# Batch 1's sums of x, their roundings and rests spread over groups 20 to 41 instead of groups 2 to 7

## The chip, the cores and the metric

The kernel runs on one core of one Trainium2 chip. The metric is the device time of one execution in microseconds (us); lower is better. The engines are TensorE (PE, with its weight loads shown as PEld), VectorE (DVE), ScalarE (ACT), GpSimd (POOL) and SyncE (SP, which issues nearly all DMAs). Each runs its own list of instructions in the order written, and they wait for one another by semaphores.

## What is computed

Two layers on x of 2 batches x 1024 tokens x 256 features, in float32. The first is a mixture of 8 experts and a shared one, all of them computed for every token; the second is a pooling by an attention over the tokens. Cut to what matters:

```
g = einsum('bsd,edf->ebsf', x, Wg)            # 8 experts, F = 1024, and a shared one (Sg, Su, Sd)
u = einsum('bsd,edf->ebsf', x, Wu)
expert_outs = einsum('ebsf,efd->ebsd', silu(g) * u, Wd)
x = x + (1 - sg) * einsum('be,ebsd->bsd', probs, expert_outs) + sg * shared
x = x + pooled(x)                             # the second layer
```

## The kernel before

**Groups.** A group is one batch and one of 72 uses (9 experts x 8 tiles of 128 hidden columns). Groups 0 to 71 are batch 0, groups 72 to 143 batch 1. Tokens are on the free axis, in two halves of 512; `xT[b, k, half]` holds the features `k*128..` of them.

**Seven products instead of eight.** Gate and up together are a 2 x 2 block product (2 halves of the tokens, 2 halves of the features, gate and up). The kernel computes it with seven products of sums of blocks, numbered 1 to 7. For x these are four sums (numbers 5, 7, 6 and 3, written by `combine_x`) and three plain blocks (1, 2 and 4). Each operand is used as a rounded part and the rest that the rounding left: `round_x` (ScalarE) writes the rounded part `xs_hi`, `rest_x` (VectorE) subtracts it and writes `xs_lo`. `three_pass` makes each product out of three matmuls (hi x hi, lo x hi, hi x lo). The seven operands of x are made once per batch. Those of batch 0 are needed at once; those of batch 1 are first read by group 72 (`product` waits for `xs_split` when the group is the first of its batch).

**One group on TensorE** (groups 2 to 71): product 4 of group i (`p4`, on `e_ps`), product 1 of group i+1 (`gate_start`, on `g_ps`), product 5 of group i (`p5`, on `v_ps`), the down product of half 0 of group i-2 (6 matmuls on `acc`), product 2 of group i+1 (`gate_end`, on `g_ps`), product 3 of group i (`p3`, on `v_ps`), products 7 and 6 of group i+1 (`p7` on `e_ps`, `p6` on `v_ps`), and the down product of half 1 of group i-2 (6 on `acc`). These are 33 matmuls of 128 x 128 by 512. In the views a product of x is three rows, L1567, L1568 and L1569.

**What TensorE waits for in a group.** `gate_end(i+1)` waits for ScalarE's `seed(i+1)` (L875, a copy of product 1 into the bank of the up sums). `p5(i)` waits for `keep_v(i)` (L893, `v_part`). `p3(i)` waits for VectorE's `second_up(i)` (L1220). The weights are prepared three groups ahead.

**One group on ScalarE**: `seed(i+1)` L875, silu of the second half L899, silu of the first L881, `round_h` of half 1 (L905), `keep_p7` L887, `round_h` of half 0 (L905), `keep_v(i+1)` L893, `round_w` of group i+3's weights L847, then the `round_x` of the group if any (L836), then `round_td` (L862, odd groups) or `round_d` (L857, even groups): the roundings of the down weights.

**One group on VectorE**: `second_gate` L1215, `second_up` L1220, `hidden_second` L1247, `rest_w` L1178, `hidden_first` L1266, two `rest_h` L1290, and at the end of the group the `combine_x` and `rest_x` of the group if any (L1150 to L1160, L1167).

**GpSimd** makes the sums of the gate and up weights in even groups (L567, L569, L570, after their DMA) and, in odd groups, after ScalarE's L857, the rests and sums of the down weights (L587, L607, L601, L602, L603).

Which group has which of batch 1's pieces is written out in three dictionaries: `ROUND_X1` in ScalarE's list, `COMBINE_X1` and `REST_X1` in VectorE's. Batch 1's sums go to buffers of their own (`s_tmp`), and the blocks are read from `xT`.

Of the kernel before, what the change touches and what calls it, by code (L numbers as in the profile page):

```python
# [32 lines left out]
def cond_resid_kernel(nc, x, fside, shared_gate, prompt_type, Wg, Wu, Wd, Sg, Su, Sd, W1, b1, v, out):  # L33
    B, S, D = x.shape
    E, _, F = Wg.shape
    A = W1.shape[1]
    KD = D // P
# [44 lines left out]
    with ExitStack() as ctx:  # L82
# [334 lines left out]
        CONST_STEPS = 1 + 2 * NT + 2 + 4 + 2 + 1 + 3 + 1 + 1 + 1 + 1 + 6 + 3 + 3 + B * (2 + 4 + 6 + 3)  # L417

        SQ = {5: 0, 7: 1, 6: 2, 3: 3}

        BLOCK = {1: (0, 0), 2: (0, 1), 4: (1, 1)}
        ROUNDED = ((1, 2, 4, 7, 6, 5, 3), (1, 2, 7, 6, 4, 5, 3))
        COPIED = (1, 4, 2)

        def sum_of(b, q):

            if b == 0:
                return {7: acc[0][1], 5: v_ps[1], 6: acc[0][0], 3: acc[1][0]}[q][:]
            return s_tmp[SQ[q]][:]

        def x_source(b, q):
            if q in SQ:
                return sum_of(b, q)
            t, k = BLOCK[q]
            return xT[:, b, k, t * BANK:(t + 1) * BANK] if b else acc[k][t][:]
# [380 lines left out]
        def _(act):  # L816
# [13 lines left out]
            def round_x(b, q):  # L830

                if q in SQ:
                    act.wait_ge(s_done[b], SQ[q] + 1)
                elif b == 0:
                    act.wait_ge(xT_done, BLOCK[q][0] * KD + BLOCK[q][1] + 1)
                nc.scalar.activation(xs_hi[b][:, XQ[q], :], x_source(b, q), ACT.Copy).then_inc(xs_hi_done[b], 1)  # L836

            def round_w(n):

                act.wait_ge(t_step, 3 * (n // PAIR + 2 if n >= PAIR else n + 1))  # L840
                if n >= WR:
                    act.wait_ge(p_done[3], n - WR + 1)
                    act.wait_ge(wq_stored[n % WR], n // WR * 16)
                s, j = n // PAIR % RAWS, n % PAIR

                part = slice(2 if n == 1 else 0, NP)
                nc.scalar.activation(weights(n)[0][:, part, :], raw[:, s, 1 + part.start:8, j * P:(j + 1) * P],  # L847
                                     ACT.Copy).then_inc(gu_hi_done, 1)
# [188 lines left out]

            act.wait_ge(s_done[0], SQ[6] + 1)
            round_x(0, 5)
# [2 lines left out]
            keep_v(0)  # L1042
            round_w(1)

            ROUND_X1 = {3: (1, 2), 4: (7, 6), 5: (4, 5), 6: (3,)}
            for i in range(NU):
                seed(i + 1)
                gate_second(i)
# [17 lines left out]
                if i in round_at and i:  # L1066
                    round_w(round_at[i])
                for q in ROUND_X1.get(i, ()):
                    round_x(1, q)
# [67 lines left out]
        def _(dve):  # L1137
# [5 lines left out]
            def combine_x(b, q):  # L1143
                a11, a12, a21, a22 = (half_of(b, t, k) for t in range(NT) for k in range(KD))
                if b:

                    dve.wait_ge(xs_split[0], NP)
                dst = sum_of(b, q)
                if q == 5:
                    ins = nc.vector.scalar_tensor_tensor(out=dst, in0=a21 if b else acc[0][1][:], scalar=-1.0, in1=a22,  # L1150
                                                         op0=ALU.mult, op1=ALU.subtract)
                elif q == 7:
                    ins = nc.vector.tensor_tensor(dst, a11, a21 if b else acc[0][1][:], ALU.subtract)
                elif q == 6:
                    dve.wait_ge(s_done[b], SQ[5] + 1)
                    ins = nc.vector.scalar_tensor_tensor(out=dst, in0=sum_of(b, 5), scalar=-1.0, in1=a11,
                                                         op0=ALU.mult, op1=ALU.subtract)
                else:
                    dve.wait_ge(s_done[b], SQ[6] + 1)
                    ins = nc.vector.tensor_tensor(dst, a12, sum_of(b, 6), ALU.subtract)  # L1160
                ins.then_inc(s_done[b], 1)

            def rest_x(b, q):
                dve.wait_ge(xs_hi_done[b], ROUNDED[b].index(q) + 1)
                if b == 0 and q == 4:
                    dve.wait_ge(xT_copied, COPIED.index(q) + 1)
                nc.vector.tensor_tensor(xs_lo[b][:, XQ[q], :], x_source(b, q),  # L1167
                                        xs_hi[b][:, XQ[q], :].bitcast(F32), ALU.subtract).then_inc(xs_split[b], 1)
# [30 lines left out]
                                    weights(1)[0][:, 0:2, :].bitcast(F32), ALU.subtract).then_inc(gu1_split, 1)  # L1199
            rest_x(0, 5)  # L1200

            COMBINE_X1 = {2: (5, 7), 3: (6,), 4: (3,)}
            REST_X1 = {4: (1,), 5: (2, 7), 6: (6, 4), 7: (5, 3)}

            def gate_of(i):
                b, n = groups[i][:2]
# [237 lines left out]
            for i in range(NU):  # L1444
# [14 lines left out]
                if i == 2:  # L1459
                    dve.wait_ge(xT_copied, len(BLOCK) + KD * NT)  # L1460
                for q in COMBINE_X1.get(i, ()):
                    combine_x(1, q)
                for q in REST_X1.get(i, ()):
                    rest_x(1, q)
# [441 lines left out]
```

## Time and profile before

| What | Value |
|---|---|
| Median of 3 runs | 1111.87 us (1111.15 to 1112.04) |
| The profiled execution's own time | 1111.37 us |
| Its span, first to last instruction | 1109.7 us |
| Busy: TensorE, VectorE, ScalarE, GpSimd | 99%, 85%, 67%, 54% |
| TensorE's granted clock | 1.0 of full speed throughout |

The span is 1.67 us shorter than the time of the execution that it belongs to. In the windows view a stretch is followed by its length and by each engine's busy time with its count of instructions, then the granted clock, the DMA engines' share and GB/s. In a timeline a row is start, duration, engine, line, operation, what is written and read, and in brackets the idle time before it with what ended it. A TensorE that is busy 99% of the span sets the time; what the others do counts only where it makes TensorE wait.

### The profile page before, as it was taken

Reading aid. Unit: us, or ns where it says so; the run is one execution under the profiler, and the core shown is the slowest. Engines: PE = TensorE matmul, PEld = TensorE weight load, DVE = VectorE, ACT = ScalarE, POOL = GpSimd, SP = SyncE. Lnnn points to the kernel's source line nnn. Section 1 sums busy time; section 2 is a strip of 40 time slices with the busy share of each in tenths; the row PEclk is TensorE's granted clock in tenths of the full one; section 3 lists DMA queues with packets and bytes.
Section 4 is the critical chain, followed back from the end, with each engine's and each line's share of the span. In section 5 each row is a group of like instructions: output and inputs, shape, how many; then the busy total and the mean of one; then the engine's idle time right before and its main releaser. Section 6 shows DMA issues by size and latency. Waiting matters only on the chain.

```text
span 1109.7 us, 15979 instructions
## 1 busy us (share of the span) xinstructions
PE 1101.2 (99%) x4856; PEld 903.2 (81%) x4856; DVE 948.5 (85%) x1219; ACT 748.2 (67%) x1339; POOL 602.4 (54%) x524
## 2 busy tenths in 40 slices
PE   8999999999999999999999999999999999999998
PEld 6778888888888888888888888888788888888876
DVE  6898888888888888888689888888789988888985
ACT  6777776776677667677666666666666666666673
POOL 7566666556656665665336565654343444444451
PEclk9999999999999999999999999999999999999999
DMA  7556766766666666666775555555554555555512
GB/s 263 195 221 254 266 236 243 261 231 241 250 259 238 247 256 229 237 261 247 280 235 209 201 204 209 208 209 206 175 180 175 205 209 208 209 200 198 199 69 77
DMA packets 66484, 241.24 MB, mean 217 GB/s; under 512 B 6496, under 2 KB 38752, under 8 KB 57184
## 3 DMA queue, kind: packets, MB, share of 16 engines
q1 hardware_dynamic: 65584, 239.70, 59.5%
q8 instruction: 40, 0.66, 0.2%
q10 hardware_dynamic: 816, 0.52, 0.1%
q14 instruction: 44, 0.36, 0.1%
HBM read 134.29 MB, written 105.91 MB: 216 GB/s over the span
## 4 chain that ended last, share of the span: by engine, by line
PE 92%; DVE 2%; ACT 1%; issue 1%; POOL 1%; DVEq 0%; ACTq 0%; POOLq 0%
PE acc_of L1567 10%; PE acc_of L1569 10%; PE acc_of L1568 10%; PE v_both L1567 8%; PE v_both L1569 8%; PE v_both L1568 8%; PE g_ps L1567 6%; PE e_ps L1567 6%; PE e_ps L1568 6%; PE e_ps L1569 6%; PE g_ps L1569 6%; PE g_ps L1568 6%; DVE x L1419 0%; DVE a_lo L1275 0%; PE acc_of L1682 0%
## 5 line engine op out<-in xcount | busy, mean ns | idle before, releaser
L881 ACT ACTIVATE silu<-g_ps 128x512 f32<-128x512 f32 x144 | 86.2, 599 | 166.5 <-PE g_ps L1569 166.4
L1567 PE MATMUL v_both<-xs_hi,wq 128*128 128x512 f32 x432 | 168.8, 391 | 0.6 <-DVE xs_lo L1167 0.4
L1569 PE MATMUL v_both<-xs_lo,wq 128*128 128x512 f32 x432 | 168.1, 389 | 0.0
L1568 PE MATMUL v_both<-xs_hi,wq 128*128 128x512 f32 x432 | 168.1, 389 | 0.0
L1220 DVE TENSOR_TENSOR up<-v_both,p_sb 128x512 f32<-128x512 f32 x144 | 99.4, 690 | 47.4 <-PE v_both L1569 43.8
L748 POOL TENSOR_TENSOR a<-a,a_own 128x512 f32<-128x512 f32 x35 | 56.1, 1603 | 133.7 <-DVE a_own L1247 133.7
L1215 DVE TENSOR_TENSOR gate<-e_ps,v_part 128x512 f32<-128x512 f32 x144 | 98.9, 687 | 30.8 <-PE e_ps L1569 29.9
L887 ACT ACTIVATE p_sb<-e_ps 128x512 f32<-128x512 f32 x144 | 86.3, 599 | 51.0 <-PE e_ps L1569 50.2
L1178 DVE TENSOR_TENSOR wq<-raw,wq 128x896 fp32r<-128x896 f32 (+1 forms) x70 | 118.5, 1692 | 0.0
L1567 PE MATMUL g_ps<-xs_hi,wq 128*128 128x512 f32 x288 | 113.1, 393 | 1.6 <-ACT v_both L875 1.2
L1567 PE MATMUL e_ps<-xs_hi,wq 128*128 128x512 f32 x288 | 112.4, 390 | 0.7 <-ACT p_sb L887 0.4
L1569 PE MATMUL g_ps<-xs_lo,wq 128*128 128x512 f32 x288 | 112.1, 389 | 0.0
L1568 PE MATMUL g_ps<-xs_hi,wq 128*128 128x512 f32 x288 | 112.1, 389 | 0.0
L1568 PE MATMUL e_ps<-xs_hi,wq 128*128 128x512 f32 x288 | 112.1, 389 | 0.0
L1569 PE MATMUL e_ps<-xs_lo,wq 128*128 128x512 f32 x288 | 112.1, 389 | 0.0
L1567 PE MATMUL acc_of<-h_hi,wd 128*128 128x512 f32 x288 | 112.0, 389 | 0.0
L1568 PE MATMUL acc_of<-h_hi,wd 128*128 128x512 f32 x288 | 112.0, 389 | 0.0
L1569 PE MATMUL acc_of<-h_lo,wd 128*128 128x512 f32 x288 | 112.0, 389 | 0.0
L875 ACT ACTIVATE v_both<-g_ps 128x512 f32<-128x512 f32 x144 | 84.5, 587 | 40.6 <-PE g_ps L1569 40.0
L745 POOL TENSOR_TENSOR s<-a_own,a 128x512 f32<-128x512 f32 x35 | 55.1, 1575 | 96.7 <-DVE a_own L1266 94.8
L1247 DVE SCALAR_TENSOR_TENSOR h<-silu,gates,up 128x512 f32<-128x512 f32 x72 | 95.3, 1323 | 11.6 <-ACT silu L899 6.4
L587 POOL TENSOR_TENSOR wd<-raw_d,wd 128x512 fp32r<-128x512 f32 x35 | 45.3, 1295 | 109.3 <-ACT wd L857 109.3
(267 smaller groups left out, 2862.7 us busy)
## 6 DMA issues: line engine op xcount, KB each, us to landing
wq_kept<-wq SPq DMA_DIRECT2D x72, 896.0 KB, 4.5
wq<-wq_kept SPq DMA_DIRECT2D x72, 896.0 KB, 4.5
wd_kept<-wd SPq DMA_DIRECT2D x36, 1024.0 KB, 6.5
wd<-wd_kept SPq DMA_DIRECT2D x36, 1024.0 KB, 6.1
raw_d<-in_L_cond_Wd SPq DMA_DIRECT2D x32, 256.0 KB, 4.5
raw<-in_L_cond_Wg SPq DMA_DIRECT2D x31, 256.0 KB, 2.6
raw<-in_L_cond_Wu SPq DMA_DIRECT2D x31, 256.0 KB, 3.2
out_x<-x SPq DMA_DIRECT2D x8, 256.0 KB, 2.1
```

Of the source, the lines that this page charges most:

```text
L745: nc.gpsimd.tensor_tensor(s3[:], a_own[:], a21[p % 2][:], ALU.subtract).then_inc(sum_made["s3"], 1)
L748: nc.gpsimd.tensor_tensor(a21[p % 2][:], a21[p % 2][:], a_own[:], ALU.add).then_inc(sum_made["s1"], 1)
L875: nc.scalar.activation(v_ps[i % 2][:], g_ps[:], ACT.Copy).then_inc(seeded, 1)
L881: nc.scalar.activation(silu0[:, i % 2, :], g_ps[:], ACT.Silu).then_inc(silu0_done, 1)
L887: nc.scalar.activation(p7_sb[:], e_ps[:], ACT.Copy).then_inc(p7_copied, 1)
L1178: nc.vector.tensor_tensor(lo[:, part, :], raw[:, s, 1 + part.start:8, j * P:(j + 1) * P], hi[:, part, :].bitcast(F32), ALU.subtract).then_ ...
L1215: nc.vector.tensor_tensor(gate1[:], e_ps[:], v_part[:], ALU.add).then_inc(gate1_done, 1)
L1220: nc.vector.tensor_tensor(up1[:], v_ps[i % 2][:], p7_sb[:], ALU.add).then_inc(up1_done, 1)
L1247: nc.vector.scalar_tensor_tensor(out=dst[:], in0=silu1[:], scalar=gate_of(i), in1=up1[:], op0=ALU.mult, op1=ALU.mult).then_inc(h_done[1], 1)
L1567: nc.tensor.matmul(ps, w_hi, a_hi, start=start, stop=False, skip_group_check=True)
L1568: nc.tensor.matmul(ps, w_lo, a_hi, start=False, stop=False, skip_group_check=True)
L1569: return nc.tensor.matmul(ps, w_hi, a_lo, start=False, stop=stop, skip_group_check=True)
```

## The change

The three dictionaries are filled otherwise, and nothing else is touched. `X1_AT` is 20. The four sums (5, 7, 6, 3) stand at the end of groups 20, 22, 24 and 26 on VectorE, one in each; the seven roundings (1, 2, 7, 6, 4, 5, 3) at the end of the even groups 28 to 40 on ScalarE, one in each; the seven rests in the same order at the end of the odd groups 29 to 41 on VectorE. Before, VectorE had sums 5 and 7 in group 2, sum 6 in group 3, sum 3 and a rest in group 4, and two rests in each of groups 5, 6 and 7; ScalarE had two roundings in each of groups 3, 4 and 5 and one in group 6.

```diff
+        X1_AT = 20
+
...
-            ROUND_X1 = {3: (1, 2), 4: (7, 6), 5: (4, 5), 6: (3,)}
+            ROUND_X1 = {X1_AT + 8 + 2 * k: (q,) for k, q in enumerate(ROUNDED[1])}
...
-            COMBINE_X1 = {2: (5, 7), 3: (6,), 4: (3,)}
-            REST_X1 = {4: (1,), 5: (2, 7), 6: (6, 4), 7: (5, 3)}
+            COMBINE_X1 = {X1_AT + 2 * k: (q,) for k, q in enumerate(SQ)}
+            REST_X1 = {X1_AT + 9 + 2 * k: (q,) for k, q in enumerate(ROUNDED[1])}
```

`ROUNDED[1]` is (1, 2, 7, 6, 4, 5, 3), and the keys of `SQ` are 5, 7, 6, 3 in this order.

## Rows read from the trace of the kernel before

**Rows 1.** Windows view, groups 20 to 41: stretch, busy PE, PEld, DVE, ACT, POOL, clock.

```profile
165.00:330.00 165.00, 165.00 (x730) 136.67 (x729) 139.04 (x155) 115.30 (x199) 101.51 (x88) 1.00 0.66 246
```

**Rows 2.** Timeline of TensorE: product 4's first matmul, groups 4, 6, 7, 29 and 30.

```profile
42.98 0.39 PE L1567 MATMUL e_ps<-xs_hi,wq 128*128 128x512 f32 x1
...
59.30 0.39 PE L1567 MATMUL e_ps<-xs_hi,wq 128*128 128x512 f32 x1
...
67.62 0.39 PE L1567 MATMUL e_ps<-xs_hi,wq 128*128 128x512 f32 x1
...
232.18 0.39 PE L1567 MATMUL e_ps<-xs_hi,wq 128*128 128x512 f32 x1
...
239.66 0.39 PE L1567 MATMUL e_ps<-xs_hi,wq 128*128 128x512 f32 x1
```

**Rows 3.** Timeline of TensorE's weight loads, 43 to 64 us: those that waited.

```profile
44.45 0.19 PEld L1567 LDWEIGHTS v_both<-xs_hi,wq 128*128 128x128 f32 x1 [0.36 <-ACT v_part L893]
...
47.33 0.19 PEld L1567 LDWEIGHTS g_ps<-xs_hi,wq 128*128 128x128 f32 x1 [0.97 <-ACT v_both L875]
...
55.07 0.19 PEld L1567 LDWEIGHTS g_ps<-xs_hi,wq 128*128 128x128 f32 x1 [0.37 <-ACT v_both L875]
...
63.37 0.19 PEld L1567 LDWEIGHTS g_ps<-xs_hi,wq 128*128 128x128 f32 x1 [0.90 <-ACT v_both L875]
```

**Rows 4.** Timeline of ScalarE, from the end of group 3 to the next seed.

```profile
45.12 1.15 ACT L836 ACTIVATE xs_hi<-xT 128x512 fp32r<-128x512 f32 x2
46.16 0.63 ACT L862 ACTIVATE wd<-raw_d 128x512 fp32r<-128x512 f32 x1
46.68 0.59 ACT L875 ACTIVATE v_both<-g_ps 128x512 f32<-128x512 f32 x1
```

**Rows 5.** Timeline of VectorE, end of group 2 and group 3.

```profile
36.60 0.68 DVE L1150 SCALAR_TENSOR_TENSOR s_tmp<-xT 128x512 f32<-128x512 f32 x1
...
39.18 1.88 DVE L1247 SCALAR_TENSOR_TENSOR h<-silu,gates,up 128x512 f32<-128x512 f32 x1
...
42.53 0.74 DVE L1266 SCALAR_TENSOR_TENSOR v_both<-silu,gates,v_both 128x512 f32<-128x512 f32 x1
```

**Rows 6.** Timeline of GpSimd in group 3.

```profile
39.22 1.29 POOL L607 TENSOR_TENSOR wd<-raw_d,wd 128x512 fp32r<-128x512 f32 x1
```

**Rows 7.** Timeline of ScalarE in groups 29 and 33.

```profile
233.74 0.58 ACT L875 ACTIVATE v_both<-g_ps 128x512 f32<-128x512 f32 x1
...
239.64 0.59 ACT L893 ACTIVATE v_part<-v_both 128x512 f32<-128x512 f32 x1
...
269.77 0.59 ACT L893 ACTIVATE v_part<-v_both 128x512 f32<-128x512 f32 x1
```

**Rows 8.** Timeline of VectorE in groups 29 and 30.

```profile
235.21 1.68 DVE L1247 SCALAR_TENSOR_TENSOR h<-silu,gates,up 128x512 f32<-128x512 f32 x1
...
240.54 0.69 DVE L1215 TENSOR_TENSOR gate<-e_ps,v_part 128x512 f32<-128x512 f32 x1
241.90 0.69 DVE L1220 TENSOR_TENSOR up<-v_both,p_sb 128x512 f32<-128x512 f32 x1 [0.67 <-PE v_both L1569]
```

**Rows 9.** Timeline of GpSimd in groups 29 and 30.

```profile
233.79 1.30 POOL L587 TENSOR_TENSOR wd<-raw_d,wd 128x512 fp32r<-128x512 f32 x1 [2.71 <-ACT wd L857]
235.04 1.30 POOL L607 TENSOR_TENSOR wd<-raw_d,wd 128x512 fp32r<-128x512 f32 x1
...
238.84 0.46 POOL L603 TENSOR_TENSOR raw_d<-raw_d 128x128 f32<-128x128 f32 x1
241.99 1.30 POOL L567 TENSOR_TENSOR raw<-raw 128x512 f32<-128x512 f32 x1 [2.68 <-DMA raw<-in_L_cond_Wu]
```

**Rows 10.** Timelines of VectorE and GpSimd in group 37.

```profile
295.05 0.79 DVE L1247 SCALAR_TENSOR_TENSOR h<-silu,gates,up 128x512 f32<-128x512 f32 x1
295.75 2.18 DVE L1178 TENSOR_TENSOR wq<-raw,wq 128x896 fp32r<-128x896 f32 x1
...
295.23 1.75 POOL L607 TENSOR_TENSOR wd<-raw_d,wd 128x512 fp32r<-128x512 f32 x1
```

## The prediction

> **What bounds the kernel now.** I first read the windows view of the stretch into which the work is moved. In groups 20 to 41 TensorE is busy for all of 165 us, while VectorE has 26.0 us free and ScalarE 49.7 us, over 22 groups some 1.18 and 2.26 us a group [rows 1]. The other engines count there only if they hold TensorE up. Next the timeline of TensorE gives the length of a group without waiting: from product 4 of group 29 to that of group 30 it is 239.66 - 232.18 = 7.48 us, or 0.2267 us for each of 33 matmuls [rows 2]. Then I took the same mark in the stretch from which the work is taken. From group 4 to group 7 it moves 67.62 - 42.98 = 24.64 us, where three groups without waiting need 22.44: 2.20 us are lost there [rows 2]. From group 6 to 7 alone it is 8.32, a loss of 0.84; groups 4 and 5 together lose 1.36. This is all that the change can give back.
>
> The waits say who causes it. The weight loads of TensorE wait four times in this stretch: once for `v_part` (0.36 us idle) and three times for the seed, L875 (0.97, 0.37 and 0.90) [rows 3]. Their 2.60 us of idle time are more than the 2.20 lost, since a load normally runs a little ahead of its matmul; I price by the marks.
>
> **What is taken away.** ScalarE's end of group 3 shows the mechanism: the two roundings start at 45.12, the rounding of the down weights follows at 46.16, and the seed at 46.68 [rows 4]. The two cost 46.16 - 45.12 = 1.04 us, 0.52 each. The seed ends at 47.27, and the load that waited for it starts at 47.33 [rows 3, 4]. Without the roundings the seed would end at 46.23. Group 4's product 4 starts at 42.98, `gate_end` comes 15 matmuls later, at 46.38 without any wait [rows 2]; its weights load one matmul earlier, at 46.15. So the roundings explain nearly the whole of this stall, and the two later ones follow the same pattern (two roundings in group 4, then two in group 5). What is left, 0.08 us, falls away if VectorE is ahead too, which it is, as follows.
>
> The first stall, at 44.45, lies before any rounding. It goes back to VectorE. Group 2 ends with two sums, the first at 36.60 [rows 5]; like all these pieces they have 128 x 512 elements and take 0.68 us, 0.60 of it before the next instruction begins. Group 3's first step comes 1.2 us late, and its `hidden_second` (L1247) starts at 39.18 and takes 1.88 us [rows 5]. That is no work of its own: GpSimd's L607 starts at 39.22 and ends at 40.51 [rows 6], and L1247 ends 0.55 us after it, at 41.06. Group 29 repeats it: L607 runs from 235.04 to 236.34 and L1247 from 235.21 to 236.89, again 0.55 after [rows 8, 9]. In group 37 L1247 starts 0.18 us ahead of L607 instead, takes only 0.79, and L607 grows from 1.30 to 1.75 us [rows 10]. Without the two sums L1247 starts up to 1.20 us earlier, at 37.98 at the earliest; the silu that it waits for stands behind other work of ScalarE, so I estimate that a quarter of it comes through, which gives 38.9. The lead of 0.18 us over L607 that was enough in group 37 asks for 39.04, only 0.14 earlier than now. L1247 then gets through first and ends near 39.8 (39.22 and 0.55) instead of 41.06, so `rest_w`, even at the 2.18 us of group 37, ends near 41.9 and `hidden_first` starts there instead of at 42.53 [rows 5, 10]: 0.6 us earlier, and `v_part`, which comes after it, with it. The load idled 0.36. So I take the first stall as gone too; the other bound keeps all of it, at most 0.36.
>
> The Trainium skill, "SBUF — State Buffer", section "Who interferes with whom", says that a VectorE instruction with two inputs in SBUF contends with a GpSimd instruction that reads SBUF, and that whichever issues first holds the shared port for its whole length while the other blocks. Group 37 against group 29 agrees with it, 0.79 against 1.68 us. By the rule as much as by the rows the sum is a gain of 2.20 with the first stall and about 2.0 without it.
>
> **What is added.** The four sums in groups 20 to 26 and the seven rests in groups 29 to 41 cost VectorE 0.60 us each, eleven times, at the group's end. VectorE then starts `second_gate` of the next group late by at most 0.60. In group 30 `second_gate` starts at 240.54, and `second_up` begins only at 241.90, after 0.67 us in which it waits for TensorE [rows 8]. The delay goes into this idle time: `second_gate` would end its slot at 241.74, still before 241.90. Nothing after it moves. If the cover were gone, `p3` would be next: its weights load at product 4 plus 17 matmuls, 243.52 in group 30, where `second_up` ends at 242.59 [rows 2, 8], so another 0.9 us are to spare. I take nothing.
>
> The seven roundings cost ScalarE 0.52 us each in the even groups 28 to 40, one in a group, before L857 and the next seed. After group 28 the seed starts at 233.74 [rows 7]; pushed by all of 0.52 it ends at about 234.84. `gate_end` comes 15 matmuls after 232.18, at 235.58, its load at 235.35 [rows 2]. That leaves 0.5 us. One rounding fits; two, as before, with a ScalarE that was late already, did not. I take nothing.
>
> L857 moves by 0.52 as well, and GpSimd's L587 starts when it is done [rows 9]. No DMA is issued or moved past: SP's queue is untouched, the roundings stand behind `round_w`, and GpSimd has 2.69 us between the end of L603 (239.30) and the next L567 (241.99) [rows 9], into which the shift goes. In this gap the rests of the odd groups also run, so they meet no GpSimd instruction; if one did, it would wait for at most a long one, 1.30 us, against cushions of 0.67 and 0.9.
>
> What the shift of GpSimd may change is `v_part`. In group 29 it starts at 239.64 and ends at 240.23; `p5` comes 6 matmuls after 239.66, at 241.02, its load at 240.79 [rows 2, 7]. In group 33 it ends at 270.36, and the load (four groups of 7.48 later) is at 270.71: 0.35 to spare [rows 2, 7]. If L607 moved 0.52 later and L1247 still waited for it, `v_part` would end at 270.88, too late. But with L587 shifted, from 233.79 to 234.31, L607 starts at 235.56, and L1247, ready at 235.21, is ahead of it by 0.35, as it was in group 37 by 0.18 [rows 8 to 10]. It then ends about 0.55 after L587's end, at 236.2, earlier than now. I take nothing, and keep the other end as a rival.
>
> **The sum.** The profiled execution took 1111.37 us: its span of 1109.7 and 1.67 around it. Less 2.20 that is 1109.17. The median of the runs shown, 1111.87, is 0.50 above that execution, so the forecast for it is 1109.67, say 1109.7. TensorE is busy without a break behind group 7, so what is saved there stays saved to the end. The clock is granted in full already [rows 1] and gives nothing more.
>
> **Rivals.** Differences of under 0.2%, here 2.22 us, are about what a measurement of this kernel can't tell from no change; the whole gain is 0.198%, at this very edge.
>
> - All four stalls go and the added work is hidden: 1109.7. Chance 0.62.
> - The first stall stays, because L1247 in group 3 still comes behind L607: up to 0.36 less gain, about 1109.9 to 1110.0. For it speaks that group 29, without any backlog, shows this order [rows 8, 9]; against it the 0.3 us gained. Chance 0.13.
> - New small stalls in the odd groups 29 to 41: L607 is shifted and L1247 is still caught behind it, so that `v_part` is late. The price lies between the 0.17 us by which `v_part` would be late after group 33 (270.88 against 270.71) and the 0.36 of the stall near 44 us [rows 3]; at 0.23, seven times are 1.6 us, and the time is 1111.3. The port rule named above decides it, by which of the two issues first. The spare of 0.35 in group 33 against a shift of 0.52 speaks for it; group 37, whose order it would take over, against it. Chance 0.12.
> - Half of the loss stays, since the early groups are late for other reasons too (the backlog from the start): 1110.8. Chance 0.06.
> - Slower: each rounding in its new place makes a seed late, as two did in group 3. The price is that of group 3's stall, 0.97 of idle load, or 0.82 in lost time if the 2.20 lost for 2.60 idle hold for it [rows 2, 3]: 7 x 0.82 = 5.7, and the time is 1115.4. It decides when the seed ends later than one matmul ahead of `gate_end`; the 0.5 us left [rows 2, 7] speak against it. Chance 0.05.
> - No effect, as the stalls move to another wait of equal length: 1111.9. Chance 0.02.
>
> **Numbers.** The likeliest case gives 1109.7; with the spread of the runs shown (0.9 us from lowest to highest) it lies between 1109.1 and 1110.3. Up to 1111.3 the range takes in the first stall, half of the loss and the small stalls. More than 0.2% faster means below 1109.65: a little under half of the first case and a few hundredths of the others, 0.32. Slower by over 0.2% is the fifth case, 0.05. The rest, 0.63, is within 0.2%.
>
> **What the profile would show.** Right: from product 4 of group 4 to that of group 7 TensorE moves about 22.4 us; no load in 43 to 64 us waits for L875 or L893; L836 for batch 1 stands between 230 and 325 us; 33 matmuls still take 7.48 us in groups 20 to 41; L1247 in group 3 takes under 1 us. The second case shows a wait for L893 near 44 us, the third such waits in the groups after 29, the fifth waits for L875 there. What would make the forecast wrong is a VectorE or ScalarE that stays late for some reason that these rows don't show, or a GpSimd that falls into another rhythm.

## The result, and the profile after

The changed kernel takes 1109.28 us (median of 11 runs, 1108.79 to 1109.93); the kernel before takes 1111.37 beside it (11 runs). The ratio is 0.9981, with a 95% interval of 0.9974 to 0.9989: 2.09 us, 0.19% faster, which lies within the 0.2% that the prediction set as its bound. The forecast was 1109.7 us and a gain of 2.20.

The profiled execution took 1109.28 us too, with a span of 1107.6 against 1109.7. The marks of product 4 show where the difference is. The timeline of TensorE, changed kernel, groups 4, 6, 7, 29 and 30 (its lines stand two lower in the code, L1569 for L1567):

```profile
42.73 0.39 PE L1569 MATMUL e_ps<-xs_hi,wq 128*128 128x512 f32 x1
...
57.69 0.39 PE L1569 MATMUL e_ps<-xs_hi,wq 128*128 128x512 f32 x1
...
65.17 0.39 PE L1569 MATMUL e_ps<-xs_hi,wq 128*128 128x512 f32 x1
...
229.73 0.39 PE L1569 MATMUL e_ps<-xs_hi,wq 128*128 128x512 f32 x1
...
237.21 0.39 PE L1569 MATMUL e_ps<-xs_hi,wq 128*128 128x512 f32 x1
```

From group 4 to group 7 it now takes 65.17 - 42.73 = 22.44 us, three times 7.48 to the hundredth, where it took 24.64 [rows 2]. The late groups keep their 7.48. Between 33 and 560 us the waits view of TensorE and its weight loads is empty, so all four waits of [rows 3] are gone and none has come in their place.

Group 3 on VectorE, which [rows 5] showed with an L1247 of 1.88 us (L1249 here), and GpSimd beside it, timelines:

```profile
37.49 0.69 DVE L1222 TENSOR_TENSOR up<-v_both,p_sb 128x512 f32<-128x512 f32 x1 [0.39 <-PE v_both L1571]
38.63 0.94 DVE L1249 SCALAR_TENSOR_TENSOR h<-silu,gates,up 128x512 f32<-128x512 f32 x1 [0.45 <-ACT silu L901]
39.50 2.18 DVE L1180 TENSOR_TENSOR wq<-raw,wq 128x896 fp32r<-128x896 f32 x1
41.60 0.75 DVE L1268 SCALAR_TENSOR_TENSOR v_both<-silu,gates,v_both 128x512 f32<-128x512 f32 x1
...
38.99 1.74 POOL L609 TENSOR_TENSOR wd<-raw_d,wd 128x512 fp32r<-128x512 f32 x1
```

`hidden_second` starts 0.36 us ahead of GpSimd's rest of the down weights, takes 0.94, and GpSimd's instruction has the 1.74 us instead. VectorE now waits for others in this group (0.39 and 0.45 us).

The end of the same group on ScalarE, against [rows 4]: no roundings of x between the weights' rounding and the down weights' one.

```profile
43.35 0.95 ACT L849 ACTIVATE wq<-raw 128x896 fp32r<-128x896 f32 x1
44.19 0.63 ACT L864 ACTIVATE wd<-raw_d 128x512 fp32r<-128x512 f32 x1
44.71 0.60 ACT L877 ACTIVATE v_both<-g_ps 128x512 f32<-128x512 f32 x1
```

The seed ends at 45.31. The load of `gate_end` comes 14 matmuls after 42.73, at 45.90, so 0.59 us are to spare.

The new place. Busy times by engine over 22 groups, windows view (the columns are those of [rows 1]):

```profile
163.00:328.00 165.00, 165.00 (x730) 136.62 (x729) 141.76 (x165) 118.80 (x207) 104.40 (x88) 1.00 0.66 247
```

TensorE is still busy for the whole stretch. ScalarE has 3.50 us more than in [rows 1], about the seven roundings at 0.52. VectorE has only 2.72 us more, though eleven pieces at 0.60 would be 6.6: in the lines view of the two stretches the 22 `hidden_second` take 24.4 us in place of 30.5, since they pass ahead of GpSimd more often, and the 22 `rest_w` behind them 39.0 in place of 36.3.

What a piece does there is seen best after group 31, in which `hidden_second` did come behind GpSimd. Timelines of VectorE and GpSimd:

```profile
247.72 1.85 DVE L1249 SCALAR_TENSOR_TENSOR h<-silu,gates,up 128x512 f32<-128x512 f32 x1
...
253.05 0.68 DVE L1169 TENSOR_TENSOR xs_lo<-xT,xs_hi 128x512 fp32r<-128x512 f32 x1
253.65 0.68 DVE L1217 TENSOR_TENSOR gate<-e_ps,v_part 128x512 f32<-128x512 f32 x1
254.41 0.69 DVE L1222 TENSOR_TENSOR up<-v_both,p_sb 128x512 f32<-128x512 f32 x1
...
247.72 1.29 POOL L609 TENSOR_TENSOR wd<-raw_d,wd 128x512 fp32r<-128x512 f32 x1
```

Group 31's first step began at 245.57, so group 32's was due at 253.05; the rest takes that slot and it begins at 253.65, all of the 0.60 late. `second_up` was due at 254.41 (group 31's at 246.93, plus 7.48) and begins at 254.41. The idle 0.67 us ahead of it [rows 8] took up the whole delay.

ScalarE's worst place is the end of group 32:

```profile
260.79 0.63 ACT L838 ACTIVATE xs_hi<-s_tmp 128x512 fp32r<-128x512 f32 x1
261.31 0.63 ACT L859 ACTIVATE wd<-raw_d 128x512 fp32r<-128x512 f32 x1
261.83 0.60 ACT L877 ACTIVATE v_both<-g_ps 128x512 f32<-128x512 f32 x1
```

The seed ends at 262.43. Product 4 of group 33 is four groups behind that of group 29, at 259.65, and the load 14 matmuls later, at 262.82: 0.39 us to spare, with the rounding's 0.52 already taken.

### The profile page after: what moved, and what is told of

It reads as the page before. It is cut to its first block, busy times and chain, and to the rows that moved or that the text cites. A ratio compares the mean times of both kernels' runs of the same rounds, so it can differ in the third digit from the quotient of the medians.

```text
span 1107.6 us, 15979 instructions
## 1 busy us (share of the span) xinstructions
PE 1099.7 (99%) x4856; PEld 902.4 (81%) x4856; DVE 943.5 (85%) x1219; ACT 747.8 (68%) x1339; POOL 606.6 (55%) x524
## 4 chain that ended last, share of the span: by engine, by line
PE 93%; POOL 3%; DVE 1%; issue 1%; DMA 0%; ACT 0%; ACTq 0%; DVEq 0%; POOLq 0%
PE acc_of L1569 11%; PE acc_of L1571 11%; PE acc_of L1570 11%; PE v_both L1569 9%; PE v_both L1571 8%; PE v_both L1570 8%; PE g_ps L1569 6%; PE e_ps L1569 6%; PE e_ps L1571 6%; PE e_ps L1570 6%; PE g_ps L1570 6%; PE g_ps L1571 6%; DVE a_lo L1277 0%; POOL mask_part L680 0%; DMA raw<-in_L_cond_Wg 0%
## 5 line engine op out<-in xcount | busy, mean ns | idle before, releaser
L1569 PE MATMUL v_both<-xs_hi,wq 128*128 128x512 f32 x432 | 168.5, 390 | 0.3 <-DVE xs_lo L1169 0.2
L1180 DVE TENSOR_TENSOR wq<-raw,wq 128x896 fp32r<-128x896 f32 (+1 forms) x70 | 121.8, 1740 | 0.0
L1569 PE MATMUL g_ps<-xs_hi,wq 128*128 128x512 f32 x288 | 112.8, 392 | 0.7 <-ACT v_both L877 0.2
L1569 PE MATMUL e_ps<-xs_hi,wq 128*128 128x512 f32 x288 | 112.4, 390 | 1.0 <-POOL wq L564 0.6
L1569 PE MATMUL acc_of<-h_hi,wd 128*128 128x512 f32 x288 | 112.0, 389 | 0.0
L589 POOL TENSOR_TENSOR wd<-raw_d,wd 128x512 fp32r<-128x512 f32 x35 | 45.3, 1295 | 108.8 <-ACT wd L859 108.8
L1277 DVE TENSOR_TENSOR a_lo<-a_own,a_hi 128x512 fp32r<-128x512 f32 x72 | 84.9, 1179 | 14.5 <-ACT a_hi L937 14.5
```

Source lines behind the costliest of these rows:

```text
L1180: nc.vector.tensor_tensor(lo[:, part, :], raw[:, s, 1 + part.start:8, j * P:(j + 1) * P], hi[:, part, :].bitcast(F32), ALU.subtract).then_ ...
L1277: nc.vector.tensor_tensor(lo, src[:], hi.bitcast(F32), ALU.subtract).then_inc(c_split[q], 1)
L1569: nc.tensor.matmul(ps, w_hi, a_hi, start=start, stop=False, skip_group_check=True)
```

## The experiments

All are the changed kernel with other numbers in its dictionaries; the computation is the same. They ran on two chips in three batches (e1 to e4 on one; e5 to e8, then e9 and e10 on the other), with the kernel before beside each batch (1111.87, 1111.50 and 1112.05 us there), so the ratios compare. As the effects are near what times can tell, I also read the marks of product 4 in groups 3 and 72 from the one profiled execution of each kernel. 69 groups without a wait take 516.12 us; what is over is lost to waits.

| Kernel | Median us | Ratio to before (95%) | Marks, us | Lost, us |
|---|---|---|---|---|
| before | | | 35.51, 553.82 | 2.19 |
| the change | 1109.28 | 0.9981 (0.9974 to 0.9989) | 35.25, 551.37 | 0.00 |
| e1, all bunched, late | 1111.10 | 0.9992 (0.9984 to 1.0001) | 35.50, 553.05 | 1.43 |
| e2, sums early | 1110.11 | 0.9983 (0.9975 to 0.9992) | 35.68, 552.03 | 0.23 |
| e3, only rests moved | 1112.23 | 1.0002 (0.9993 to 1.0011) | 35.41, 553.66 | 2.13 |
| e4, spread from group 2 | 1109.60 | 0.9981 (0.9972 to 0.9990) | 35.51, 551.72 | 0.09 |
| e5, roundings bunched, late | 1110.55 | 0.9990 (0.9981 to 0.9999) | 35.88, 553.08 | 1.08 |
| e6, sums bunched, late | 1109.08 | 0.9979 (0.9971 to 0.9988) | 35.39, 551.51 | 0.00 |
| e7, two roundings, every second even group | 1109.23 | 0.9980 (0.9971 to 0.9988) | 35.41, 551.61 | 0.08 |
| e8, three roundings in a group | 1109.61 | 0.9982 (0.9973 to 0.9991) | 35.62, 552.34 | 0.60 |
| e9, blocks' roundings early | 1110.09 | 0.9983 (0.9974 to 0.9992) | 35.65, 552.56 | 0.79 |
| e10, the same and sums early | 1110.83 | 0.9989 (0.9980 to 0.9998) | 35.32, 552.93 | 1.49 |

The first mark varies from 35.25 to 35.88 between executions, and what lies behind group 72 by 0.8 us. Intervals of neighbouring ratios overlap; the marks are what tells them apart.

Four of the executions (e4, e5, e9 and e10) lose 0.09 to 0.20 us in group 3 itself, with a wait of 0.21 to 0.30 for `v_part` near 37 us; the other eight lose nothing there. Their edits aren't the cause, for these come later: up to there e5 and e9 have the code of the changed kernel, and the early sums of e4 and e10 stand at the end of group 2, behind this wait. The traces show what differs, earlier in group 2. There `hidden_second` meets GpSimd's first sum of weights (L569), which starts when a DMA has landed. Timelines of VectorE and GpSimd in group 2, first the changed kernel, then e9:

```profile
31.57 0.75 DVE L1249 SCALAR_TENSOR_TENSOR h<-silu,gates,up 128x512 f32<-128x512 f32 x1 [0.80 <-ACT silu L901]
...
31.92 1.56 POOL L569 TENSOR_TENSOR raw<-raw 128x512 f32<-128x512 f32 x1 [2.08 <-DMA raw<-in_L_cond_Wu]
...
31.97 1.65 DVE L1249 SCALAR_TENSOR_TENSOR h<-silu,gates,up 128x512 f32<-128x512 f32 x1 [0.81 <-ACT silu L901]
...
31.77 1.29 POOL L569 TENSOR_TENSOR raw<-raw 128x512 f32<-128x512 f32 x1 [1.53 <-DMA raw<-in_L_cond_Wu]
```

In the eight, VectorE starts 0.20 to 0.40 us ahead and takes 0.75; in the four it starts 0.10 to 0.21 behind and takes 1.64 to 1.74. Losses in group 3 therefore belong to the execution and not to the edit.

**e1: as bunched as before, 18 groups later.**

```diff
+ROUND_X1 = {21: (1, 2), 22: (7, 6), 23: (4, 5), 24: (3,)}
+COMBINE_X1 = {20: (5, 7), 21: (6,), 22: (3,)}
+REST_X1 = {22: (1,), 23: (2, 7), 24: (6, 4), 25: (5, 3)}
```

> The pieces stand as bunched as they did before the change, but 18 groups later (sums in groups 20 to 22, roundings two to a group in 21 to 23, rests in 22 to 25). Theory (bunching costs only where the engines are already behind, in the first groups; two roundings push a seed by 1.04 us, which in a settled group is just the spare): no stall or a few tenths, 1109.3 to 1109.9 us, the time of the changed kernel within 0.6. Rival (bunching itself costs, wherever it stands): the same 2.2 us of waits now near 180 us, 1111.3 us.

Lost: 1.43 us, and 0.9992. The theory fell as it stood: most of the loss comes along with the bunch. The weight loads that waited, timeline of TensorE's loads in groups 21 to 24:

```profile
181.39 0.19 PEld L1569 LDWEIGHTS g_ps<-xs_hi,wq 128*128 128x128 f32 x1 [0.63 <-ACT v_both L877]
...
188.94 0.19 PEld L1569 LDWEIGHTS g_ps<-xs_hi,wq 128*128 128x128 f32 x1 [0.18 <-ACT v_both L877]
...
197.24 0.19 PEld L1569 LDWEIGHTS g_ps<-xs_hi,wq 128*128 128x128 f32 x1 [0.90 <-ACT v_both L877]
```

They are the three waits for the seed of [rows 3] over again (0.97, 0.37 and 0.90 there), the first two smaller, and the wait for `v_part` missing. So a settled pipeline saves a third of the loss, no more.

**e2: the sums alone back in groups 2 to 4.**

```diff
+COMBINE_X1 = {2: (5, 7), 3: (6,), 4: (3,)}
```

> Only the four sums go back to groups 2 to 4; roundings and rests stay spread. Theory (the two sums in group 2 make VectorE's L1247 of group 3 come behind GpSimd's rest of the down weights, and that is the first stall; the roundings made the other three): one wait for the copy into v_part near 44 us, 0.2 to 0.3 us lost, L1247 of group 3 near 1.9 us long, 1109.5 us. Rival A (the sums put VectorE behind for several groups and carry half of the loss): 1110.4 us. Rival B (the sums cost nothing, L1247 is caught or free by chance): 1109.3 us and no wait.

Lost: 0.23 us, the first stall and nothing else. Group 3, timelines of the weight loads, VectorE and GpSimd:

```profile
44.62 0.19 PEld L1569 LDWEIGHTS v_both<-xs_hi,wq 128*128 128x128 f32 x1 [0.36 <-ACT v_part L895]
...
39.36 1.88 DVE L1249 SCALAR_TENSOR_TENSOR h<-silu,gates,up 128x512 f32<-128x512 f32 x1
...
39.40 1.29 POOL L609 TENSOR_TENSOR wd<-raw_d,wd 128x512 fp32r<-128x512 f32 x1
```

`hidden_second` is caught again, 0.04 us ahead of L609 by its recorded start and 1.88 us long. In e4 one sum stands in group 2, and it takes 0.94 us as in the changed kernel: it needs both sums to be late enough. By its time alone (1110.11) this kernel can't be told from the expectation of 1109.5 or from rival A; the one wait of 0.36 speaks for the theory. Product 4 of group 4 on TensorE and the seed behind it on ScalarE, which the account below needs:

```profile
43.16 0.39 PE L1569 MATMUL e_ps<-xs_hi,wq 128*128 128x512 f32 x1
...
45.81 0.60 ACT L877 ACTIVATE v_both<-g_ps 128x512 f32<-128x512 f32 x1
```

**e3: the rests alone moved.**

```diff
+ROUND_X1 = {3: (1, 2), 4: (7, 6), 5: (4, 5), 6: (3,)}
+COMBINE_X1 = {2: (5, 7), 3: (6,), 4: (3,)}
```

> Only the seven rests are moved; sums and roundings stand bunched in groups 2 to 6 as before the change. Theory (the roundings on ScalarE hold the seeds up, and the rests on VectorE go into idle time): all four waits stay, 1111.2 to 1111.4 us. Rival (VectorE's two rests a group in groups 5 to 7 make the stalls there): the later waits go, 1110.0 to 1110.5 us.

Lost: 2.13 us. All four waits stay, 0.38 for `v_part` and 0.96, 0.38 and 0.89 for the seed:

```profile
44.36 0.19 PEld L1569 LDWEIGHTS v_both<-xs_hi,wq 128*128 128x128 f32 x1 [0.38 <-ACT v_part L895]
...
47.24 0.19 PEld L1569 LDWEIGHTS g_ps<-xs_hi,wq 128*128 128x128 f32 x1 [0.96 <-ACT v_both L877]
...
54.98 0.19 PEld L1569 LDWEIGHTS g_ps<-xs_hi,wq 128*128 128x128 f32 x1 [0.38 <-ACT v_both L877]
...
63.27 0.19 PEld L1569 LDWEIGHTS g_ps<-xs_hi,wq 128*128 128x128 f32 x1 [0.89 <-ACT v_both L877]
```

Where the rests stand makes no difference that shows (2.13 against 2.19).

**e4: the spread pattern, begun at group 2.**

```diff
-        X1_AT = 20
+        X1_AT = 2
```

> The same spread pattern, begun at group 2: sums in groups 2, 4, 6, 8, roundings in the even groups 10 to 22, rests in 11 to 23. Theory (it is the bunching in a few early groups; one sum delays VectorE by 0.6 us, which the silu's own order on ScalarE covers): no stall, 1109.3 us. Rival (the early groups have no room for any of it, and the late place is what counts): a wait near 44 us and more, 1109.6 to 1110.5 us.

Lost: 0.09 us, all of it in group 3, as told under the table; ratio 0.9981. For single pieces the late place isn't what counts.

**e5 and e6: late, with only the roundings or only the sums bunched.**

```diff
 # e5
+ROUND_X1 = {21: (1, 2), 22: (7, 6), 23: (4, 5), 24: (3,)}
+COMBINE_X1 = {12: (5,), 14: (7,), 16: (6,), 18: (3,)}
 # e6
+COMBINE_X1 = {20: (5, 7), 21: (6,), 22: (3,)}
```

> Roundings bunched late, two to a group in groups 21 to 23 as in the run where everything was bunched late; the sums spread before them (groups 12 to 18), the rests spread in 29 to 41. Theory (two roundings push a seed by 1.04 us and alone exceed what ScalarE has to spare after an odd group, some 0.5 us when L1247 came behind GpSimd; the sums add little): waits for L875 after groups 21 and 23, together 0.8 to 1.2 us lost, 1110.1 to 1110.5 us. Rival (ScalarE falls behind only with a VectorE that the bunched sums have made late): no wait, 1109.3 us.

> Sums bunched late (5 and 7 in group 20, 6 in 21, 3 in 22); roundings and rests spread as in the change. Theory (a late VectorE alone costs nothing there: L1247 of group 21 comes behind GpSimd and takes 1.9 us, but v_part keeps its spare): no wait, 1109.3 us. Rival (the sums' delay is what turns two roundings into a stall): a wait for L893 or L875 in groups 21 or 22, 1109.6 to 1110.2 us.

e6 loses nothing. e5 loses 1.08, of which 0.16 lies in group 3, ahead of the edit (43.52 - 35.88 = 7.64); 0.92 is left, nearly all after the third pair:

```profile
197.25 0.19 PEld L1569 LDWEIGHTS g_ps<-xs_hi,wq 128*128 128x128 f32 x1 [0.88 <-ACT v_both L877]
```

So it is the roundings, but not as I had it, after each odd group: no wait of this size stands after groups 21 and 22 (the first pair loses nothing, the second 0.08). The pairs add up over consecutive groups. ScalarE after the first pair:

```profile
180.65 0.59 ACT L877 ACTIVATE v_both<-g_ps 128x512 f32<-128x512 f32 x1
```

The seed ends at 181.24, and its load is due 14 matmuls after product 4 of group 22 (178.16), at 181.33: 0.09 to spare. The 0.52 that e1 lost at this place is therefore neither in e5, which has the pair without the sums, nor in e6, which has the sums without the pair. It takes both.

**e7 and e8: two roundings in every second even group, or three.**

```diff
 # e7
+ROUND_X1 = {28: (1, 2), 32: (7, 6), 36: (4, 5), 40: (3,)}
 # e8
+ROUND_X1 = {28: (1, 2, 7), 34: (6, 4, 5), 40: (3,)}
```

with one rest in each of the groups 29, 31, ... 41 as in the change.

> The seven roundings two to a group in the even groups 28, 32 and 36, one in 40; sums and rests as in the change. Theory (after an even group the seed of the changed kernel has 0.3 to 0.8 us to spare with one rounding in place; a second takes 0.52 of it): at most 0.2 us lost at each of three places, 1109.3 to 1109.8 us. Rival (two roundings in one group always stall a seed, as near the start): three waits of 0.5 to 0.9 us for L875, 1111 to 1112 us.

> Three roundings in each of groups 28 and 34, one in group 40; sums and rests as in the change. Theory (the spare is used up, so each further rounding shows as a wait): two waits for L875, after groups 28 and 34, of 0.2 to 0.8 us, together 0.7 to 1.3 us lost, 1110.0 to 1110.6 us. Rival (ScalarE's idle time of 2 us a group takes any number of roundings): no wait, 1109.3 us.

e7 has no wait at all. e8 loses 0.60, about 0.5 of it at one place, after group 28; after group 34, where the second wait was expected, three roundings pass unseen. ScalarE in e7 after group 32 and in e8 after group 28, and the load that waited in e8:

```profile
260.87 1.15 ACT L838 ACTIVATE xs_hi<-s_tmp 128x512 fp32r<-128x512 f32 x2
261.91 0.63 ACT L859 ACTIVATE wd<-raw_d 128x512 fp32r<-128x512 f32 x1
262.43 0.60 ACT L877 ACTIVATE v_both<-g_ps 128x512 f32<-128x512 f32 x1
```

```profile
231.14 1.15 ACT L838 ACTIVATE xs_hi<-xT 128x512 fp32r<-128x512 f32 x2
232.18 0.63 ACT L838 ACTIVATE xs_hi<-s_tmp 128x512 fp32r<-128x512 f32 x1
...
233.22 0.59 ACT L877 ACTIVATE v_both<-g_ps 128x512 f32<-128x512 f32 x1
...
233.86 0.19 PEld L1569 LDWEIGHTS g_ps<-xs_hi,wq 128*128 128x128 f32 x1 [0.62 <-ACT v_both L877]
```

In e7 the seed ends at 263.03. Product 4 of group 33 stands 30 groups behind 35.41, at 259.81, the load at 262.98: 0.05 late, and 0.03 is lost by the marks. In e8 it ends at 233.81; product 4 of group 29 is 26 groups behind 35.62, at 230.10, the load at 233.27: 0.54 late, about 0.5 lost.

**e9 and e10: one pair of roundings in group 3, without and with the early sums.**

```diff
-ROUNDED = ((1, 2, 4, 7, 6, 5, 3), (1, 2, 7, 6, 4, 5, 3))
+ROUNDED = ((1, 2, 4, 7, 6, 5, 3), (1, 2, 4, 7, 6, 5, 3))
+ROUND_X1 = {3: (1, 2), 4: (4,), 28: (7,), 30: (6,), 32: (5,), 34: (3,)}
+REST_X1 = {29: (1,), 31: (2,), 33: (7,), 35: (6,), 37: (4,), 39: (5,), 41: (3,)}
 # e10 also
+COMBINE_X1 = {2: (5, 7), 3: (6,), 4: (3,)}
```

> The roundings of the three plain blocks stand early again (blocks 1 and 2 together in group 3, block 4 in group 4); the other four and all sums and rests are late and spread. Theory A (two roundings hold up the seed by themselves, as the prediction said of group 3): one wait for L875 near 47 us that loses 0.6 to 0.85 us, 1109.9 to 1110.2 us. Theory B (ScalarE has room for two roundings in one group, and they stall a seed only on top of the lateness that the sums bring through L1247, or of roundings in the groups before): no wait or under 0.25 us, 1109.3 to 1109.5 us.

> As the run before, but with the four sums back in groups 2 to 4. Theory A: the wait for v_part near 44 us (0.2 us) and the same wait for L875 near 47 us as without the sums, 0.6 to 0.85 us: together about 0.9 us lost, 1110.2 us, and the sums alone explain 0.2 of the difference. Theory B: the wait for v_part (0.2) and a wait for L875 of 0.8 us near 47 us that the run without the sums did not have: 1.0 us lost, 1110.3 us.

The loads that waited, e9:

```profile
47.15 0.19 PEld L1569 LDWEIGHTS g_ps<-xs_hi,wq 128*128 128x128 f32 x1 [0.71 <-ACT v_both L877]
```

and e10:

```profile
44.68 0.19 PEld L1569 LDWEIGHTS v_both<-xs_hi,wq 128*128 128x128 f32 x1 [0.58 <-ACT v_part L895]
...
47.56 0.19 PEld L1569 LDWEIGHTS g_ps<-xs_hi,wq 128*128 128x128 f32 x1 [0.96 <-ACT v_both L877]
```

The marks of product 4 in groups 4 and 5, e9 and then e10:

```profile
43.30 0.39 PE L1569 MATMUL e_ps<-xs_hi,wq 128*128 128x512 f32 x1
...
51.41 0.39 PE L1569 MATMUL e_ps<-xs_hi,wq 128*128 128x512 f32 x1
...
43.00 0.39 PE L1569 MATMUL e_ps<-xs_hi,wq 128*128 128x512 f32 x1
...
51.77 0.39 PE L1569 MATMUL e_ps<-xs_hi,wq 128*128 128x512 f32 x1
```

From product 4 of group 4 to that of group 5, e9 takes 51.41 - 43.30 = 8.11 us, a loss of 0.63; e10 takes 51.77 - 43.00 = 8.77, a loss of 1.29 (before: 1.10, from 42.98 and 51.56). The rest of either table entry (0.16 and 0.20) lies in group 3 and belongs to the execution. What theory B asks for is absent in e9, for `hidden_second` of group 3 isn't caught; timelines of VectorE and of ScalarE's seed:

```profile
39.37 0.95 DVE L1249 SCALAR_TENSOR_TENSOR h<-silu,gates,up 128x512 f32<-128x512 f32 x1 [0.66 <-ACT silu L901]
...
46.50 0.60 ACT L877 ACTIVATE v_both<-g_ps 128x512 f32<-128x512 f32 x1
```

So the pair alone makes a stall, and theory A holds for it. The size of 0.63 has a share of the execution in it. Without a pair the seed of group 4 has 0.59 to spare in the changed kernel and 0.40 in e5, whose group 2 went as that of e9 did; 1.04 more would make it 0.45 or 0.64 late. What the sums add in group 4 comes through VectorE, in part as the wait for `v_part`, in part as a longer wait for the seed (0.96 against 0.71 of idle load): together 1.29 - 0.63 = 0.66. With that e10 lost 1.49 in all, more than either theory expected (0.9 and 1.0).

## Why the prediction was right, by its steps

**The size.** The loss of 2.20 us between groups 4 and 7 was read from the marks and came back whole: 2.19 lost before from group 3 to group 72, 0.00 after. The span fell by 2.10 and not 2.20, because the start and the end of the two executions differ: the first mark is 0.26 us earlier and the part behind group 72 0.35 longer. The level of 1109.7 was 0.4 too high since the kernel before came out at 1111.37 over 11 runs, where the three runs at hand had a median of 1111.87.

**The three waits for the seed.** Right as to the cause: e3 moves the rests and keeps them, e2 moves the roundings and they go. One term is mis-sized. The prediction priced the first wait wholly on the roundings, with 0.08 us left for VectorE, since it read the seed with the sums' delay already in it. Without sums and roundings the seed of group 4 has 0.59 to spare (the changed kernel). With the sums alone it ends at 46.41 (e2), 0.08 behind the time at which its load would be due without the first stall (14 matmuls after 43.16, at 46.33), so the sums take 0.67. The pair takes 1.04. Together this is 0.67 + 1.04 - 0.59 = 1.12, and 1.10 were lost in group 4. The pair alone would have lost some 0.45 of it (an estimate; e9 shows 0.63 in an execution whose ScalarE was late already from group 2), the sums alone 0.23 (e2), and the rest takes both.

**The first stall.** Right, and for the reason given. `hidden_second` of group 3 was estimated to start near 38.9; it starts at 38.63 in an execution that is 0.26 us earlier at product 4 of group 3, which is 38.89. How near this came is luck, for the quarter that was taken to come through had no row behind it. The instruction passes ahead of GpSimd, and `hidden_first` comes at 41.60 (estimated 41.9). e2 puts the two sums back, and the 1.88 us and the stall with them. The rule of the Trainium skill, "SBUF — State Buffer", section "Who interferes with whom", that the first to issue holds the shared port, fits group 3 in both orders: 0.94 and 1.74 us for VectorE's and GpSimd's instruction in one, 1.88 and 1.29 in the other. By the recorded starts the border isn't at zero, though, for in the second VectorE's is 0.04 us ahead and still waits (the last section has the border).

**The cost of the new place.** Right: nothing. The 0.60 of a rest goes into the 0.67 of idle time, as after group 31. The spare at the seed, put at 0.5 with one rounding from one group, is 0.39 at the end of group 32. One detail was wrong: with L589 (L587 before) pushed behind the rounding, `hidden_second` was to pass ahead of L609 in the odd groups. It does so in six of the seven from 29 to 41 (0.75 to 0.95 us long); in group 31 it is caught, at 1.85 us. This costs nothing, as `v_part` was as late in group 33 before, with 0.35 to spare. The rival of new small stalls there is not seen.

**What fell.** The remark that two roundings didn't fit "with a ScalarE that was late already". I took it into the first experiments as a theory, that bunching costs only in the early groups, and e1 refuted it as it stood: 1.43 of the 2.19 us are lost late as well. A part of it is left: a single pair costs 0.63 in group 3 (e9) and nothing in group 21 (e5) or 28 (e7). What holds in its place is a sum over the groups. A pair takes 1.04 us. With free groups ahead of it in the settled stretch it just fits (e7, and the first pair of e5), pairs in three groups in a row don't (e5), and three roundings at once fit or not (e8), I think by how late ScalarE happens to be. What the waiting load loses is about the time by which the seed is late: 0.05 late, 0.03 lost; 0.54 late, 0.5; in e9 the seed ends at 47.10, 0.63 behind a load due at 46.47 (43.30 and 14 matmuls), and 0.63 are lost.

**Still open.** Why the delay of consecutive pairs grows unevenly is not shown: in e5 the seed is 0.09 early after the first, 0.10 late after the second (188.91 against 188.81) and 0.83 late after the third (197.20 against 196.37). Why GpSimd's first sum comes ahead of VectorE in group 2 in some executions and behind it in others was not followed further than to its DMA. No kernel tried is clearly faster than the change (e6's ratio of 0.9979 can't be told from 0.9981): with no wait left from group 3 to group 72 there is nothing more to win there by placing these pieces.

## What to carry to other kernels

An engine's mean idle time says little about whether a piece of work fits. ScalarE has 2.26 us free in a settled group and three roundings (1.56 us) can still cost 0.5, because only the time between its last chain of work and the next deadline of the bound engine counts; read that as the end of the awaited instruction against the start of the load that waits for it. Work that nobody needs soon is best dealt out in single pieces, with free groups between them; then how far from the start matters little (e4), while a pair in one group can be free (e7) or cost 0.63 (e9) by what the groups before it have left. And where the bound engine has a steady period, the loss of a stretch is read to some 0.1 us from one mark per period, which is finer than the times of whole runs could tell here.

## What was not expected of the hardware

When VectorE's `hidden_second` passes ahead of GpSimd's instruction it saves 0.94 us, but its successor `rest_w` then takes 2.18 us in place of 1.62 and GpSimd's L609 1.74 in place of 1.29; of the 0.94 us only some 0.4 are left to VectorE, and GpSimd has lost 0.45. Both times of `rest_w` contain a wait. Between 38 and 550 us of the twelve traces it takes 1.08 us in the 18 places where no GpSimd instruction is running as it starts, and in the other 786 it ends 0.93 to 0.97 us after the one that is, whether that makes 1.62 or 2.18. Which of the two orders a group gets changes from group to group in the same execution, and the border is sharp. In groups 3 to 71 of the twelve traces, in all 364 places where `hidden_second` starts between 0.5 us behind and 0.37 us ahead of the rest of the down weights (L607, or L609 after the change), it was caught at every lead up to 0.05 us (it ended about 0.55 after GpSimd's instruction) and passed at every lead from 0.07; at 0.06 both occur. So group 3 before the change, with its lead of 0.04, missed the other order by some 0.03 us, where the prediction asked for 0.14 more.
